# Building the first M of a delta-rule chunk: transposing all of Z on TensorE in place of a VectorE identity fill

## The edit

`M0` multiplies Z with the whole identity, so its eight products per chunk have 128 columns in place of 64 and fill a bank in place of half of one. `M0c` copies all 512 columns (4 heads x 128) of the bank into M, where it copied 256 into every second column. `MZ` no longer writes the identity into M.

```diff
@@ M0, TensorE
                         for h in range(H):
-                            ins = pe.matmul(half4(level_bank(m, b))[:, h, :], Zs[last(m)][:, H * b + h, :],
-                                            evens(ident16[:].unsqueeze(1), 1)[:, 0].rearrange("p n c -> p (n c)"),
+                            ins = pe.matmul(bank4(level_bank(m, b))[:, h, :], Zs[last(m)][:, H * b + h, :], ident16[:],
                                             start=True, stop=True)
                         ins.then_inc(M0p[b], 1)
@@ M0c, ScalarE
                     lv.on(M0p[b])
-                    act.copy(evens(h4(Ms[last(m)], b), 1), half4(level_bank(m, b)).unsqueeze(3)).then_inc(M0_ok[b], 1)
+                    act.copy(h4(Ms[last(m)], b), bank4(level_bank(m, b))).then_inc(M0_ok[b], 1)
@@ MZ, VectorE
                         lv.on(Up, F_ok[b], back=1)
-                    dve.tensor_copy(h4(Ms[last(m)], b), ident16[:].unsqueeze(1).to_broadcast([P, H, P]))
                     dve.tensor_copy(evens(h4(Zs[last(m)], b), 1), evens(ident16[:].unsqueeze(1).to_broadcast([P, H, P]), 1))
```

## The program it belongs to

```python
def _delta_rule(q, k, v, beta):            # 2 batches x 2048 steps, 4 heads, DK 128, DV 64
    def step(S, inp):
        q_t, k_t, v_t, b_t = inp
        pred = jnp.einsum('bhk,bhkv->bhv', k_t, S)
        delta = (v_t - pred) * b_t[..., None]
        S = S + k_t[..., :, None] * delta[..., None, :]
        o_t = jnp.einsum('bhk,bhkv->bhv', q_t, S)
        return (S, o_t)
...
xn = _layernorm(x)
s = attn(xn)          # projections, _delta_rule, gated RMS norm, @ Wo
g = silu(ffn(xn))     # 8 experts, each token goes to its best one
x = x + s * g
```

## Baseline

| | |
|---|---|
| time, median of 3 (lowest to highest) | 793.43 us (793.31 to 795.04) |
| profiled execution, span | 792.3 us |
| TensorE matmul, busy | 765.0 us (97%), 8994 instructions |
| TensorE weight load, busy | 647.4 us (82%) |
| VectorE, busy | 528.3 us (67%), 1153 instructions |
| ScalarE, busy | 348.8 us (44%), 760 instructions |
| GpSimd, busy | 390.1 us (49%), 407 instructions |
| chain that ended last | TensorE 80%, VectorE 8%, issue 5%, GpSimd 5%, ScalarE 0% |
| granted TensorE clock | 9 tenths or more in all 40 slices |

### Profiler output for the unedited kernel

The page is one execution under the profiler, slowest core; times in us unless marked ns, Lnnn a source line. Parts: engine busy times, 40 slices in busy tenths (PEclk is TensorE's granted clock), DMA queues, the critical chain, the costliest instruction groups (busy, mean ns, idle before and its releaser), DMA issues.

```text
span 792.3 us, 22185 instructions
## 1 busy us (share of the span) xinstructions
PE 765.0 (97%) x8994; PEld 647.4 (82%) x8994; DVE 528.3 (67%) x1153; ACT 348.8 (44%) x760; POOL 390.1 (49%) x407
## 2 busy tenths in 40 slices
PE   6979999999999999999999999999999999999986
PEld 5957988888888888888888887888788887879853
DVE  6695465575655657456575667777777767677788
ACT  4813534454444543445344453443444444435432
POOL 3815363553635436354363545546463645445351
PEclk9999999999999999999999999999999999999999
DMA  9508932533336333263333632404142323322076
GB/s 301 191 28 335 330 142 114 195 141 146 128 115 221 135 125 127 115 236 125 121 127 119 235 116 79 163 17 182 51 135 107 128 108 128 129 108 94 30 225 221
DMA packets 37748, 116.25 MB, mean 147 GB/s; under 512 B 3664, under 2 KB 24400, under 8 KB 27664
## 3 DMA queue, kind: packets, MB, share of 16 engines
q1 hardware_dynamic: 33904, 104.62, 36.1%
q0 software_dynamic: 3744, 10.23, 3.9%
HBM read 101.33 MB, written 13.50 MB: 145 GB/s over the span
## 4 chain that ended last, share of the span: by engine, by line
PE 80%; DVE 8%; issue 5%; POOL 5%; DMA 1%; another core or an unknown queue 0%; ACT 0%; DVEq 0%; POOLq 0%; SPq 0%
PE bank L504 18%; PE bank L515 15%; PE bank L548 7%; PE bank L533 6%; PE bank L580 5%; PE bank L480 4%; PE bank L478 3%; PE bank L479 3%; PE bank L620 2%; PE bank L638 2%; PE bank L629 2%; PE bank L722 2%; POOL XTl L2396 2%; PE bank L560 2%; POOL ImM L2416 2%
## 5 line engine op out<-in xcount | busy, mean ns | idle before, releaser
L515 PE MATMUL bank<-wts,hT 128*128 128x256 f32 x624 | 170.9, 393 | 0.0
L504 PE MATMUL bank<-xsT,wts 128*128 128x128 f32 x1248 | 166.0, 281 | 0.4 <-ACT xsT L1152 0.3
L504 PEld LDWEIGHTS bank<-xsT,wts 128*128 128x128 f32 x1248 | 150.5, 192 | 11.2 <-issue 11.1
L1757 DVE TENSOR_TENSOR Pm<-bank,lvl_mask 128x256 f16<-128x256 f32 x180 | 68.3, 419 | 68.5 <-PE bank L620 65.1
L515 PEld LDWEIGHTS bank<-wts,hT 128*128 128x128 f32 x624 | 105.4, 191 | 7.3
L2396 POOL TENSOR_TENSOR XTl<-f_t,XTh 128x512 f16<-128x512 f32 x32 | 39.9, 1254 | 138.4 <-DVE XTh L1697 138.3
L1768 DVE TENSOR_TENSOR M<-bank,M 128x256 f16<-128x256 f32 x180 | 68.9, 419 | 52.9 <-PE bank L629 52.1
L1198 ACT CAST Z<-bank 128x256 f16<-128x256 f32 x180 | 59.4, 376 | 99.8 <-PE bank L638 99.7
L1143 ACT ACTIVATE hT<-bank 128x512 f32<-128x512 f32 x78 | 46.7, 599 | 46.8 <-PE bank L504 46.7
L548 PE MATMUL bank<-xT,wq_sb 128*128 128x128 f32 x512 | 63.2, 277 | 0.4 <-DVE qT16l L1702 0.4
L580 PE MATMUL bank<-wvg_sb,xT 128*128 128x512 f32 x128 | 62.7, 612 | 0.0
(11 more groups left out here) (247 smaller groups left out, 1951.2 us busy)
## 6 DMA issues: line engine op xcount, KB each, us to landing
wts<-in_fc SPq DMA_DIRECT2D x39, 1024.0 KB
wts<-in_pj SPq DMA_DIRECT2D x39, 1024.0 KB
wts<-in_x SPq DMA_DIRECT2D x10, 512.0 KB, 7.1
wts<-y_d SPq DMA_DIRECT2D x4, 1024.0 KB, 9.1
out_x<-wts SPq DMA_DIRECT2D x16, 256.0 KB, 2.2
xn_d<-wts SPq DMA_DIRECT2D x3, 1024.0 KB, 5.0
x_first<-in_x SPq DMA_DIRECT2D x4, 512.0 KB, 17.5
wts<-in_x SPq DMA_DIRECT2D x4, 256.0 KB, 3.6
```

Source lines behind the costliest of these rows:

```text
L504: ins = pe.matmul(psum[bank[n]][:, (c % 4) * P:(c % 4 + 1) * P], fcw[r][:, k, c * P:(c + 1) * P], xsT[:, k, :], start=(k == 0), stop=(k == ...
L515: ins = pe.matmul(psum[bank[0]][:, 0:D], hT[:, c, :], pjw[r][:, c, :], start=(c == 0), stop=(c == HC - 1))
L1757: dve.tensor_tensor(h4(Pms[last(m)], b).rearrange("p h (n c) -> p h n c", c=s), half4(level_bank(m, b)).rearrange("p h (n c) -> p h n c", ...
```

## Expected

TensorE was taken to bound the kernel where the change acts. The terms +0.3 + 1.3 - 1.8 - 0.6 summed to -0.8 us, giving 792.6 us, range 790.8 to 794.8.

## Timing with the edit

About level: a run takes 0.14% less time than it did.

The changed kernel takes 793.42 us (median of 20 runs, 791.86 to 794.19) beside 794.47 us (20 runs) for the kernel before, timed in turn with it. The ratio is 0.9986, 95% interval 0.998 to 0.9992: about 1.1 us less, with 0.6 to 1.6 us inside the interval. One of the 20 runs of the kernel before, at 4447.58 us, was a slow one and counts in its median but not in the ratio, which is taken over fast runs. Timed once more in another set it was 0.9987 (0.9976 to 0.9997).

A forecast was written before the change was run, and what follows sets the result against it.

The forecast's parts named there:

- The group of eight products takes 0.22 us more wherever nothing holds it: Some six groups in two-tile chunks and the last two: nothing waits, so the whole 0.22 us is added, +1.3 us.
- In the seven three-tile chunks the group already cost 0.41 us, so it costs only 0.04 us more: Seven three-tile chunks: Z comes earlier, weights load ahead, the group costs 0.45 us; about +0.04 us each, +0.3 us in all.
- The waits for Z, 2.0 us of idle time, go almost entirely and give 1.8 us: TensorE ahead of these matmuls: 2.0 us idle, 1.7 us of it ending with VectorE's Z, goes almost entirely; -1.8 us.
- The ramp gives 0.6 us, since the copy stands on the chain there with 0.56 us: In the ramp VectorE's copy of the identity lies on the chain with 0.56 us; counted as -0.6 us.
- ScalarE's copy grows to about 586 ns and stays hidden: Twice per chunk, ScalarE's copy grows from 455 to about 586 ns, hidden behind over 1.4 us of other TensorE work.
- VectorE's 20 us of copies are off the path otherwise: Apart from the waits for Z and the ramp, VectorE's 20 us of copies were taken to be off the path.
- The strongest way to a slower time: All 16 chunks pay 0.22 us, earlier Z gives nothing, ScalarE's copies delay level one: +3.5 us and some, 797 us; slower: 0.13.

## Afterwards

### Why the prediction was right

The main cause of the measured outcome is two opposite effects on TensorE, which add up to little. Multiplying Z with the whole identity, with VectorE's copy kept, made the kernel 2.0 us slower (ratio 1.0025, 1.0015 to 1.0034). Leaving out VectorE's copy alone, in chunks 1 to 14 and at the price of a wrong M, made it 3.6 us faster (0.9955, 0.9942 to 0.9968). Both together measured 1.1 us faster (0.9986, 0.998 to 0.9992). The forecast was -0.8 us, with 0.58 on a change within 0.2%. Its 792.6 us starts from 793.43 us, the median of three runs; over 20 runs the kernel before took 794.47 us and the changed one 793.42 us.

Point by point:

- *The group of eight products takes 0.22 us more wherever nothing holds it.* It did, 0.21 us each in chunks 9 to 12 and in 15: +1.05 us. The forecast counted six such places for +1.3 us, the last two chunks among them. Chunk 14 was no such place: there the matmul ahead had started 0.73 us before the group, because TensorE waited for Z, and the chunk gave 0.57 us back. The size per place was right, and one of the places was on the wrong side.
- *In the seven three-tile chunks the group already cost 0.41 us, so it costs only 0.04 us more.* This term was too small. Counted from the group's first start to the start of the matmul behind it, the group took 0.34 us before and 0.45 us after in chunks 2 to 6, +0.10 us each; with the wide product and the copy kept it was +0.11 us. The 0.41 us had been counted from the group's own start, and the 0.45 us set against it from the end of the matmul ahead.
- *The waits for Z, 2.0 us of idle time, go almost entirely and give 1.8 us.* The idle time fell by 1.3 us. Of the 2.0 us, chunk 1 had 0.76 us, chunks 13 and 14 together 0.94 us, and chunks 2 to 7 only 0.2 us; of the 0.7 us left, 0.35 us is in chunk 1 and 0.33 us in chunk 7. Idle time begins when the matmul ahead ends, and two matmuls in a row overlap, so it shows less than a wait costs: over all groups, the wide product without the copy is 2.5 us below the wide product with it.
- *Gap and group together.* Chunks 2 to 6 gained 0.1 us each, chunk 1 0.30 us and chunk 13 0.51 us. Chunk 8 stood still, since its wait inside the group went (with the copy left out alone it gained 0.22 us). Chunk 7 lost 0.41 us, in both traces of the changed kernel; that was not foreseen.
- *The ramp gives 0.6 us, since the copy stands on the chain there with 0.56 us.* Counted from its own first transposes, TensorE was 0.39 us ahead of the kernel before after this stretch, in both traces of the changed kernel. With the wide product, the long copy on ScalarE and VectorE's copy put back it was within 0.01 us of the kernel before, so the 0.39 us comes from the missing copy. The chain left VectorE: it now goes over TensorE's group and ScalarE's copy, which is the likely reason that not all of the 0.56 us came back. After the change, in order of time:

```profile
44.55 0.46 PE bank L590 x8
45.01 0.02 issue
45.03 1.07 ACT M L1177 x2
46.10 0.30 ACT gate L1171
```

- *ScalarE's copy grows to about 586 ns and stays hidden.* It measured 592 ns. With VectorE's copy kept and the whole product, TensorE ran on the same schedule within 0.04 us from 71 us to its last matmul, whether ScalarE's copy was the short one (452 ns) or the long one. Only in the ramp does the chain pass through it, as above.
- *VectorE's 20 us of copies are off the path otherwise.* So they are, but VectorE was busy only 5.1 us less. In the three-tile chunks its first instruction after the wait ends just behind GpSimd's, whichever instruction that is. VectorE and GpSimd before, in chunk 5:

```profile
305.59 1.25 DVE L1740 COPY M<-ident 128x512 f16<-128x512 f16 x1 [2.72 <-PE bank L480]
306.77 0.30 DVE L1741 COPY Z<-ident 128x256 f16<-128x256 f16 x1
```

```profile
304.41 2.28 POOL L2402 TENSOR_TENSOR PTl<-f_t,PTh 128x512 f16<-128x512 f32 x2
```

and after:

```profile
305.84 1.27 DVE L1724 COPY Z<-ident 128x256 f16<-128x256 f16 x1 [2.72 <-PE bank L465]
307.02 0.41 DVE L1726 TENSOR_TENSOR Pm<-XTh,pair 128x256 f16<-128x256 f16 x1
307.35 0.68 DVE L1778 CAST R_h<-bank 128x512 f16<-128x512 f32 x1
307.95 0.48 DVE L1724 COPY Z<-ident 128x256 f16<-128x256 f16 x1
```

```profile
304.66 2.27 POOL L2385 TENSOR_TENSOR PTl<-f_t,PTh 128x512 f16<-128x512 f32 x2
```

  GpSimd ends at 306.69 and 306.93 us, the long copy at 306.84 and 307.11 us. The copy of M had only been the one that waited. Counted from GpSimd's end, Z was complete 3.32 us later before (310.01 us) and 3.09 us later after (310.02 us): two copies less made Z 0.23 us earlier in this chunk. That was enough, because Z had come only just too late for TensorE. The page "SBUF — State Buffer" of the Trainium skill, section "SBUF: two separate sides", tells of such a wait: VectorE and GpSimd share a pair of ports as a lock held for a whole instruction, and who comes second is blocked; on VectorE's side an instruction in a 2-port fast mode needs it, and one with two SBUF inputs where GpSimd's instruction reads SBUF. By that rule the stretched instruction would be the first one that needs the lock, and the traces agree in these places: M's copy before, Z's copy after, and, in chunk 13 of the kernel before, a product of two SBUF tensors that took 1.44 us where it usually takes 0.41 us.

Why chunk 7 lost: GpSimd came later there. After the change, VectorE and then GpSimd:

```profile
404.00 1.81 DVE L1724 COPY Z<-ident 128x256 f16<-128x256 f16 x1 [2.90 <-PE bank L465]
```

```profile
400.73 1.31 POOL L2356 DMA_INDIRECT y_d<-y_sb,to_row  x1 [0.17 <-POOL y_sb L2352]
402.35 0.98 POOL L2356 DMA_INDIRECT y_d<-y_sb,to_row  x1 [0.31 <-issue]
403.36 2.27 POOL L2385 TENSOR_TENSOR PTl<-f_t,PTh 128x512 f16<-128x512 f32 x2
```

Before:

```profile
400.31 1.06 POOL L2373 DMA_INDIRECT y_d<-y_sb,to_row  x1 [0.18 <-POOL y_sb L2369]
401.68 0.98 POOL L2373 DMA_INDIRECT y_d<-y_sb,to_row  x1 [0.30 <-issue]
402.68 2.27 POOL L2402 TENSOR_TENSOR PTl<-f_t,PTh 128x512 f16<-128x512 f32 x2
```

After the change GpSimd's two products into `PTl` end 0.68 us later, the copy of Z takes 1.81 us, and TensorE's gap ahead of the group is 0.60 us where 0.11 us would do. With the copy left out alone it was 0.11 us in chunk 7 too. That is also the larger part of what is missing in the sum: over the groups, +2.02 and -3.36 us would make -1.34 us, and -0.45 us was found, of which 0.5 us is chunk 7. GpSimd's delay stands in both traces of the changed kernel and in none of the other five; why its earlier instructions took longer there was not tried.

So the mechanism was forecast, two opposite effects of nearly the same size, while several of its terms were off: the wide product cost 2.0 us over the groups where +0.3 and +1.3 us were counted, the missing copy gave back 2.5 us there where 1.8 us was counted, and the ramp gave 0.39 us where 0.6 us was counted. That the sum still came within 0.3 us of the measured change is in part luck.

What stays open: the groups (-0.45 us) and the ramp (-0.39 us) make -0.84 us, inside the interval of 0.6 to 1.6 us; whether there is more behind the 1.1 us of the timed runs, these can't say. The runs of either kernel fall into two groups more than 1 us apart, but the gain does not come from how many fall in each: the lower groups have medians of 793.43 us before and 792.17 us after, the upper ones 795.02 and 793.53 us. The strongest way to a slower time, 0.22 us on all 16 chunks with nothing given back, did not come about: even with the copy kept the price was 2.0 us, not 3.5 us, because the three-tile chunks took half of it in their waits, and chunks 0, 8, 13 and 14 still more of theirs.

### What to carry to other kernels

When a saturated TensorE waits for another engine just ahead of a small group, the group's cost and the wait must be priced together: here 64 more columns cost 0.21 us where nothing was waited for and 0.01 to 0.11 us where something was, and leaving out the two copies ahead of it was worth 3.6 us over the kernel, though in chunk 5 it made their result only 0.23 us earlier. Each half of such a change deserves its own run: leaving out the copy without paying for it on TensorE, if M could be had right another way, would be three times the gain. The busy time of an instruction that is stretched by another engine's is not a saving that its removal brings; the next one in line takes the wait over.

### What the runs showed of the hardware

- A wait moved from one VectorE instruction to the next when the first was removed: mean of Z's copy 339 ns before, 778 ns after. In the three-tile chunks the second, unstretched copy of 128x256 took 0.30 us behind M's copy and 0.48 us where it stands behind a cast from PSUM, so the second copy of M there gave back next to nothing: in chunk 5 the copy of Z ended 0.43 us behind the cast before and 0.40 us after.
- TensorE's granted clock fell in the ramp in four of seven traces. Windows of the traces before and after, 51 to 58 us (length, busy time and instructions of PE, PEld, DVE, ACT, POOL, then the clock, DMA share and GB/s), before and then after:

```profile
51.00:58.00 7.00, 5.52 (x13) 2.27 (x13) 6.88 (x10) 1.73 (x2) 0.00 (x0) 1.00 0.00 0
```

```profile
51.00:58.00 7.00, 5.88 (x8) 2.60 (x9) 6.85 (x11) 1.62 (x2) 0.00 (x0) 0.51 0.00 0
```

  A clock of 0.51 means the lower level of 1.2 GHz for nearly all of the stretch, 1.00 the level of 2.4 GHz. In the 11 us ahead TensorE had been busy 9.19 us before and 9.56 us after, about the same. It cost 0.8 to 1.6 us of TensorE's schedule, as much as the whole effect of the change. It stood in all three traces without the copy, in one of the four with it (the product alone), and not in the others, which does not settle whether the change makes it likelier.
- The mean granted clock of each timed run says a little more. Of the six traced runs for which it is on record, the two without such a drop had 1.000 and 0.999, the four with one 0.995 to 0.997. It was at least 0.999 in 15 of 52 runs of the kernel before, 1 of 30 of the changed one, 1 of 12 with the copy put back, 5 of 11 with the product alone and 2 of 5 with the copy left out alone. So the changed kernel met the drop more often than the kernel before; the cause is open. Of the 29 runs of the kernel before timed with the experiments, the eight at 1.000 took 793.19 to 793.67 us and the seventeen at 0.995 or 0.996 took 794.25 to 795.76 us, so the drop goes with the slower group there. With the copy put back it does not: the three fastest runs stand at 0.996. What parts the runs of one kernel into two groups is not shown.
